# A preln transformer block on one core: the first maximum, the first exponentials and the last inner rows' low half moved ahead

## Chip, cores and metric

The kernel runs on one core of one Trainium2 chip. The metric is the device time of one execution in microseconds (us). All times of the program before are from three runs and from one profiled execution.

## What is computed

The input is x, 4 sequences of 1024 rows of 256 values. Attention with one head of width 256 and a causal mask, then a feed-forward layer with a shared network (inner width 704) and 8 experts (inner width 176), two of them for each row:

```python
x = x + attn(layernorm(x))
x = x + ffn(layernorm(x))
# attn(z): n = layernorm(z) * gamma + beta; q, k, v = n @ qkv
#   softmax(causal(q @ k.T / 16)) @ v @ o_proj + z
# ffn(y): (silu(y @ g.T) * (y @ u.T)) @ down.T * sigmoid(y @ sg.T)
#   + sum over the two likeliest experts of weight * expert(y)
```

## The kernel before

The 4096 rows are cut into 16 pairs of two row blocks of 128. One pair is one **slot**, s = 4 b + j, with b the sequence (0 to 3) and j the pair in it (0 to 3). A slot holds work of several pairs at once: the attention of its own pair, x's norm, transposes and projections of the next, the routing of the pair before, and the shared network of pair f = s - 3. Slots with f >= 0 are those "with a network". After slot 15 come a final slot, the experts' blocks and the sums, none of which the change touches.

All products of float32 are made in two parts: a value is split into a high half (ScalarE casts, names ending in _hi) and a low half (VectorE or GpSimd subtracts, _lo), and TensorE multiplies the parts three times (`products`).

Each engine runs its own program, written out by hand: the function `slot` of an engine lists its steps in order, and semaphores tie the engines together. There is no scheduler; the order in the text is the order of issue. An engine that waits holds back all that is behind it. The SyncE queue only issues DMAs and isn't touched.

The steps that matter here, by engine, with their lines in the profile:

- VectorE (DVE): `v_lo` L1200 (v's low half), `y_norm` L1256 (y's norm of the pair before, two instructions; waits for GpSimd's `y_pow` L1738), `row_max` L1207 and L1209 (maximum of the scores and its scaling; a = 0 or 1 for the two row blocks), `pT_lo` L1217, `x_norm` L1179 and L1184, `shared_sum` L1279, `route_c` L1347 to L1355, `y_rows` L1265, `split` L1400 (low half of an expert's weights; in slots 4, 5, 8, 9, 12, 13 it stands ahead of `attended(b, j, 0)`), `route_a` L1290, `unit_a` L1364 and `unit_b` L1376 (one of the network's six units; the latter gives h), `last_lo` L1390 (low half of the sixth unit's inner rows) and `attended` (reciprocal L1225, x1 L1233, statistics L1237 and L1241, L1246), which makes a pair's x after attention.
- ScalarE (ACT): `y_hi` L908 (cast of y's norm to float16), `exps` L895 (exponentials with their row sum), `p_T` L927, `y_T` L918, `x_gamma` L948, `x_hi` L959, `h_hi` L992, `v_hi` L972.
- GpSimd (POOL): `y_lo` L1745, `x_lo` L1730, `h_lo` L1752, `scatter` L1766.
- TensorE (PE): in a slot `qk` (L236, L540), `down` (L236, L561: two halves t = 0 and 1 of a down-projection), `transpose_p` L599, `transpose_y` L575, `transpose_x` L586, `pv`, `logits` L614, `unit` (L236, out bank), `q_proj`, `v_proj`. Where j < 2, `transpose_p(b, j, 0)` stands between the two halves of `down`; where j >= 2, it stands behind them and waits for both shared sums. `down` waits for `last_lo`. `unit` u waits for h of unit u - 2.

Of the kernel before, what the change touches and what calls it, by code (L numbers as in the profile page):

```python
# [53 lines left out]
def program(nc, x, wqT, wkT, wvT, wo, gamma_beta, router, wgu, wsd, w13, w2, out):  # L54
# [153 lines left out]
    def sem(name):  # L208
        if name not in sems:
            sems[name] = nc.alloc_semaphore(name)  # L210
        return sems[name]
# [127 lines left out]
    with nc.Block() as block:  # L339
# [546 lines left out]
        def _(act):  # L886
# [117 lines left out]
            def slot(b, j, last=False):  # L1004
                s = b * SLOTS + j
                f = s - 1 - LATE
                behind = s >= 1
                if f >= 0:
                    y_hi(b, j)
                if not last:  # L1010
                    exps(b, j, 0)
                if f >= 0:
                    if j < 2 and not last:
                        p_T(b, j, 0)
                    y_T(b, j)
                if last:
                    act.wait_ge(sem("pv_done"), 2 * NP)
                if not last:
                    if f < 0 or j >= 2:
                        p_T(b, j, 0)  # L1020
                    if s + 1 < NP:
                        x_gamma(b, j)
                        x_hi(b, j)
                    if f < 0:
                        turn(s, 0)
                        if behind:
                            y_hi(b, j)
                    exps(b, j, 1)
                    turn(s, 1)
                if behind and f < 0:  # L1030
                    y_T(b, j)
                if behind:
                    copy_lgT(b, j)
                if f >= 0:
                    unit_tanh(f, 0)
                if behind:
                    route_acts(b, j)
                if f >= 0:
                    unit_tanh(f, 1)
                    h_hi(f, 0)  # L1040
                if last:
                    w2_turn(0, 1)
                turn(s, 2)
                if not last:
                    p_T(b, j, 1)
                if f >= 0:
                    h_hi(f, 1)
                if f >= 0:
                    unit_tanh(f, 2)
                if f >= 0 and not last:  # L1050
                    h_hi(f, 2)
                if f >= 0:
                    unit_tanh(f, 3)
                if last:
                    h_hi(f, 2)
                if s + 1 < NP:
                    q_hi(b, j)
                if f >= 0:
                    h_hi(f, 3)
                    unit_tanh(f, 4)  # L1060
                    unit_tanh(f, 5)
                    h_hi(f, 4)
                    h_hi(f, 5)
                if last:
                    w2_turn(1, NE)
                if s + 1 < NP:
                    v_hi(b, j)
                if s in one_split:
                    split(one_split[s])
# [78 lines left out]
        def _(dve):  # L1148
# [53 lines left out]
            def row_max(b, j, a):  # L1202

                g = (b * SLOTS + j) * 2 + a
                n = (2 * j + a + 1) * P
                wait(dve, "qk_done", g + 1)
                dve.tensor_reduce(rmax[:, a:a + 1], scores[:, 0:n], AX.X, ALU.max).then_inc(sem("rmax_done"), 1)  # L1207
                wait(dve, "rmax_done", g + 1)
                ts(nmax[:, a:a + 1], rmax[:, a:a + 1], -SCALE, None, ALU.mult  # L1209
                   ).then_inc(sem("nmax_done"), 1)  # L1210
# [38 lines left out]
            def y_norm(b, j):  # L1249

                p = b * SLOTS + j - 1
                par, ring = (j + 1) % 2, (j + 3) % 4
                wait(dve, "ypow_done", p + 1)
                wait(dve, "y16lo_done", p)
                for t in range(2):
                    ins = ts(ny[:, t, :], x1[:, ring, t, :], mv2[:, par, t, 0:1], r2[:, par, t:t + 1],  # L1256
                             ALU.subtract, ALU.mult)
                ins.then_inc(sem("yn_done"), 1)
# [126 lines left out]
            def last_lo(f):  # L1385

                u = UNITS - 1
                at = Unit(f, u)
                wait(dve, "hhi_done", UNITS * (f + 1))
                tt(at.hT[0:64, 0, u, :], at.h32[64:P, :], at.hT[64:P, 0, u, :].bitcast(f32), ALU.subtract  # L1390
                   ).then_inc(sem("hlast_done"), 1)
# [15 lines left out]
            def slot(b, j):  # L1407
                s = b * SLOTS + j
                f = s - 1 - LATE
                behind, behind2 = s >= 1, s >= 2  # L1410
                v_lo(b, j - 1)
                if f < 0:
                    row_max(b, j, 0)
                    x_norm(b, j)
                    if behind:
                        y_norm(b, j)
                    for i in range(len(chunks_of(j, 0))):
                        pT_lo(b, j, 0, i)
                    turn(s, 0)
                    if behind2:  # L1420
                        route_c(b, j)
                    row_max(b, j, 1)
                    if behind:
                        y_rows(b, j)
                    turn(s, 1)
                else:
                    y_norm(b, j)
                    row_max(b, j, 0)
                    if f >= 1 and j >= 2:
                        shared_sum(f - 1, 0)  # L1430
                    if j < 2:
                        pT_lo(b, j, 0, 0)
                    if s + 1 < NP:
                        x_norm(b, j)
                    if f >= 1:
                        if j < 2:
                            shared_sum(f - 1, 0)
                        shared_sum(f - 1, 1)
                    route_c(b, j)
                    y_rows(b, j)  # L1440
                    if j >= 2:
                        for i in range(len(chunks_of(j, 0))):
                            pT_lo(b, j, 0, i)
                    row_max(b, j, 1)
                    if s - 1 in one_split:
                        split(one_split[s - 1])
                attended(b, j, 0)
                if behind:
                    route_a(b, j)
                    for u in range(2):  # L1450
                        if f >= 0:
                            unit_a(f, u)
                        route_b(b, j, 2 * u)
                        if f >= 0:
                            unit_b(f, u)
                        route_b(b, j, 2 * u + 1)
                for i in range(len(chunks_of(j, 1))):
                    pT_lo(b, j, 1, i)
                    if behind:
                        route_b(b, j, 4 + i)  # L1460
                turn(s, 2)
                if behind:
                    route_b(b, j, *range(4 + len(chunks_of(j, 1)), 6))
                    for u in (2, 3):
                        if f >= 0:
                            unit_a(f, u)
                        route_b(b, j, 2 * u + 2)
                        if f >= 0:
                            unit_b(f, u)
                        route_b(b, j, 2 * u + 3)  # L1470
                if s + 1 < NP:
                    q_lo(b, j)
                if s + 2 < NP:
                    x_stats(b, j)
                if behind:
                    route_b(b, j, 10)
                    if f >= 0:
                        unit_a(f, 4)
                    route_b(b, j, 11)
                    if f >= 0:  # L1480
                        unit_b(f, 4)
                    route_b(b, j, 12)
                    if f >= 0:
                        unit_a(f, 5)
                    route_b(b, j, 13)
                    if f >= 0:
                        unit_b(f, 5)
                if behind and j >= 1:
                    route_b(b, j, 14, 15)

                def between(i):
                    if behind and i < 3 and (j == 0 or i == 2):
                        route_b(b, j, 14 + i)
                    if f >= 0 and i == 2 and j < 2:
                        last_lo(f)

                if f >= 0 and j >= 2:
                    last_lo(f)
                attended(b, j, 1, between)

            def regions_end():
# [431 lines left out]
```

## Time and profile before

| | us |
|---|---|
| runs, median of 3 (lowest, highest) | 646.39 (646.1, 648.35) |
| the profiled execution | 646.43 |
| its span | 644.7 |
| busy in it: PE | 576.3 |
| DVE | 509.3 |
| ACT | 297.8 |
| POOL | 303.3 |

The profiled execution's own time is 1.7 us more than its span. The mean granted clock of TensorE is 0.968 of full speed. Busy shares are averages over the whole span; which engine sets the end of a slot is read from its timeline: a bracket behind a row gives the idle time of the engine ahead of it and what ended it. Starts can lie up to 0.1 us before the end of the row above, as instructions of one engine overlap.

### The profile page before, as it was taken

To read this page: it belongs to the slowest core of one execution; us is meant where nothing else is said; L and a number is where in the kernel's file an instruction comes from. 1 tells how busy PE (TensorE), PEld (TensorE's weight loads), DVE (VectorE), ACT (ScalarE), POOL (GpSimd) and SP (SyncE) were. 2 spreads that over 40 slices of the span, in tenths; PEclk is the share of its full clock that TensorE was granted. 3 is DMA by queue.
4 is the path that set the end of the run, shared out by engine and by line. 5 is a ranking of instruction groups with operands and counts; after the bars stand their busy time and mean duration, and the time that the engine had idled before them with its cause. 6 is when DMAs were issued, how large, how long until landed. Compare 5 with 4: busy or idle time off the path is not lost. (4 is left out here: it accounts for less than half of the span.)

```text
span 644.7 us, 14990 instructions
## 1 busy us (share of the span) xinstructions
PE 576.3 (89%) x4467; PEld 534.4 (83%) x4467; DVE 509.3 (79%) x1725; ACT 297.8 (46%) x711; POOL 303.3 (47%) x429
## 2 busy tenths in 40 slices
PE   5767689989999989999988999966999999999987
PEld 4647589879999889899987999855899999999982
DVE  4768778889787779797888987776688888888795
ACT  2453364553544545445454453333455555555421
POOL 3323343644525446344364454265255555565632
PEclk9678899999999989999999999997899999999989
DMA  5215530220110202102011012134675555554398
GB/s 182 58 31 168 172 96 2 89 69 22 67 34 34 82 9 89 44 25 66 9 59 39 13 52 77 41 98 115 185 226 158 141 165 146 150 164 133 109 385 339
DMA packets 46100, 66.74 MB, mean 104 GB/s; under 512 B 6224, under 2 KB 33360, under 8 KB 45904
## 3 DMA queue, kind: packets, MB, share of 16 engines
q1 hardware_dynamic: 39504, 47.97, 24.9%
q0 software_dynamic: 6528, 17.90, 7.7%
q8 instruction: 39, 0.64, 0.4%
q14 instruction: 29, 0.24, 0.1%
HBM read 36.40 MB, written 30.50 MB: 104 GB/s over the span
## 5 line engine op out<-in xcount | busy, mean ns | idle before, releaser
L236 PE MATMUL bank<-yT,wG 128*128 128x256 f32 x924 | 122.4, 285 | 7.0 <-DVE h L1376 6.5
L236 PEld LDWEIGHTS bank<-yT,wG 128*128 128x128 f32 x924 | 113.9, 190 | 10.4 <-issue 9.7
L1872 POOL DMA_INDIRECT exp_tab<-eo,rows x72 | 70.9, 984 | 30.4 <-issue 26.3
L236 PE MATMUL probsT<-wE,rT 128*128 x432 | 82.4, 327 | 0.5 <-ACT rT L1098 0.5
L1766 POOL DMA_INDIRECT row_tab<-y,di x64 | 62.8, 981 | 17.6 <-issue 17.5
L236 PEld LDWEIGHTS probsT<-wE,rT 128*128 128x128 f32 x432 | 69.4, 191 | 0.7 <-issue 0.7
L1752 POOL TENSOR_TENSOR hT<-h,hT 128x256 fp32r<-128x256 f32 x68 | 50.1, 743 | 38.3 <-ACT hT L992 37.8
L236 PE MATMUL probsT<-wS,hT 128*128 128x256 f32 x420 | 58.5, 293 | 9.7 <-issue 6.8
L992 ACT ACTIVATE hT<-h 128x256 fp32r<-128x256 f32 x84 | 35.0, 417 | 61.6 <-DVE h L1376 61.4
L236 PEld LDWEIGHTS probsT<-wS,hT 128*128 128x128 f32 x420 | 54.0, 197 | 10.8 <-issue 10.7
L1730 POOL TENSOR_TENSOR xT<-xg,xT 128x512 fp32r<-128x512 f32 x16 | 21.3, 1331 | 87.0 <-ACT xT L959 87.0
L236 PE MATMUL scores<-xT,qT 128*128 128x512 f32 (+2 forms) x288 | 61.6, 359 | 0.1
L236 PE MATMUL bank<-vp,pT 128*128 128x256 f32 x432 | 59.5, 289 | 0.9 <-DVE pT L1217 0.9
L236 PEld LDWEIGHTS bank<-vp,pT 128*128 128x128 f32 x432 | 54.8, 194 | 1.5 <-DVE pT L1217 1.5
L1108 ACT ACTIVATE eth<-probsT 128x176 f32<-128x176 f32 x72 | 22.9, 318 | 66.7 <-PE probsT L236 66.7
L236 PEld LDWEIGHTS scores<-xT,qT 128*128 128x128 f32 x288 | 48.6, 194 | 6.0 <-DVE qT L1193 0.2
L1098 ACT ACTIVATE rT<-scores 128x512 fp32r<-128x512 f16 x72 | 43.0, 598 | 6.8 <-PE scores L792 6.3
L981 ACT ACTIVATE th<-bank 128x256 f32<-128x256 f32 x84 | 31.8, 379 | 29.7 <-PE bank L236 29.6
L1364 DVE SCALAR_TENSOR_TENSOR th<-th,bank 128x256 f32<-128x256 f32 x84 | 34.9, 415 | 11.7 <-ACT th L981 10.9
L236 PE MATMUL bank<-w2s,ehT 128*128 x216 | 43.6, 310 | 0.1
L1376 DVE SCALAR_TENSOR_TENSOR h<-th,bank 128x256 f32<-128x256 f32 x84 | 35.4, 422 | 6.7 <-POOL hT L1752 4.2
L1652 DVE TENSOR_SCALAR eo<-bank,rows 128x256 f32<-128x256 f32 x72 | 34.8, 484 | 3.4 <-PE bank L823 1.1
(220 smaller groups left out, 1251.7 us busy)
## 6 DMA issues: line engine op xcount, KB each, us to landing
rows<-row_tab SPq DMA_DIRECT2D x72, 129.0 KB, 2.2
cx<-exp_tab SPq DMA_DIRECT2D x32, 256.0 KB, 5.7
x_in<-x SPq DMA_DIRECT2D x16, 256.0 KB, 3.4
xs_tab<-x SPq DMA_DIRECT2D x16, 256.0 KB, 2.2
acc<-xs_tab SPq DMA_DIRECT2D x16, 256.0 KB, 3.3
out<-acc SPq DMA_DIRECT2D x16, 256.0 KB, 4.6
stage<-w SPq DMA_DIRECT2D x8, 352.0 KB, 3.3
stage<-wgu SPq DMA_DIRECT2D x4, 352.0 KB, 5.2
```

The costliest lines, as they stand in the source:

```text
L236: ins = pe.matmul(dst, lhs(a), rhs(b), start=first and n == 0, stop=last and n == 2)
L981: act.activation(at.th[0:m, :], at.g[0:m, 0:256], ACT.Tanh, scale=0.5).then_inc(sem("th_done"), 1)
L992: act.activation(at.hT[q0:P, 0, u, :], at.h32[q0:P, :], ACT.Copy).then_inc(sem("hhi_done"), 1)
L1098: act.activation(rT[:, v, :, :, :].rearrange("p h k n -> p (h k n)"), banks[v].bitcast(f16)[:, 0:512], ACT.Copy, scale=1.0 / UP).then_inc( ...
L1108: act.activation(eth[:, u % 2, :], banks[2 + u % 2][:, 0:FE], ACT.Tanh, scale=0.5).then_inc(sem("eth_done"), 1)
L1364: stt(a, at.th[0:m, :], 1.0, at.g[0:m, 0:256], ALU.add, ALU.mult).then_inc(sem("ha_done"), 1)
L1376: stt(at.h32[P - m:P, :], at.th[P - m:P, :], 0.5, up, ALU.mult, ALU.mult).then_inc(sem("h_done"), 1)
L1652: ts(eo[:, r % EO, :], banks[6 + r % 2][:, 0:D], rows[:, r, :].bitcast(f32)[:, D + 1:D + 2], None, ALU.mult).then_inc(sem("eo_done"), 1)
L1730: pool.tensor_tensor(xT[:, 1, :, c:c + 2 * P], xg[:, :, :], xT[:, 0, :, c:c + 2 * P].bitcast(f32), ALU.subtract).then_inc(sem("xlo_done"), 1)
L1752: pool.tensor_tensor(at.hT[:, 1, u, :], at.h32, at.hT[:, 0, u, :].bitcast(f32), ALU.subtract).then_inc(sem("hlo_done"), 1)
L1766: pool.indirect_dma_start(out=row_tab, out_offset=bass.IndirectOffsetOnAxis(ap=di[:, par, k, t:t + 1], axis=0), in_=y16[:, par, k, t, :].b ...
L1872: pool.indirect_dma_start(out=exp_tab, out_offset=bass.IndirectOffsetOnAxis(ap=rows[:, u, :].bitcast(i32)[:, D:D + 1], axis=0), in_=eo[:, ...
```

## The change

In the slots with j = 0 or 1 and a network, VectorE takes the first maximum (and its scaling) ahead of y's norm, ScalarE the first exponentials ahead of y's cast, and VectorE the sixth unit's low half ahead of `attended(b, j, 1)` where it stood inside it. In slots without a network nothing moves: VectorE's maximum was already first there, and ScalarE's cast stood behind the exponentials. TensorE, GpSimd and SyncE keep their order.

```diff
--- before.py
+++ after.py
@@ -1005,9 +1005,11 @@
                 s = b * SLOTS + j
                 f = s - 1 - LATE
                 behind = s >= 1
+                if j < 2 and not last:
+                    exps(b, j, 0)
                 if f >= 0:
                     y_hi(b, j)
-                if not last:
+                if j >= 2:
                     exps(b, j, 0)
                 if f >= 0:
                     if j < 2 and not last:
@@ -1424,8 +1426,11 @@
                         y_rows(b, j)
                     turn(s, 1)
                 else:
+                    if j < 2:
+                        row_max(b, j, 0)
                     y_norm(b, j)
-                    row_max(b, j, 0)
+                    if j >= 2:
+                        row_max(b, j, 0)
                     if f >= 1 and j >= 2:
                         shared_sum(f - 1, 0)
                     if j < 2:
@@ -1491,10 +1496,8 @@
                 def between(i):
                     if behind and i < 3 and (j == 0 or i == 2):
                         route_b(b, j, 14 + i)
-                    if f >= 0 and i == 2 and j < 2:
-                        last_lo(f)
-
-                if f >= 0 and j >= 2:
+
+                if f >= 0:
                     last_lo(f)
                 attended(b, j, 1, between)
```

VectorE at the start of slot 9, where v's low half is followed by y's norm and the first maximum; before:

```order
L1200 TENSOR_TENSOR vp<-bank,vp 128x512
L1256 TENSOR_SCALAR ny<-x_58,mv_85,r_89 128x256 x2
L1207 TENSOR_REDUCE rmax<-scores 128x1
L1209 TENSOR_SCALAR nmax<-rmax 128x1
L1217 TENSOR_TENSOR pT<-probsT,pT 128x384
L1179 TENSOR_SCALAR nx<-x_in,mv_84,r_87 128x256 x2
```

and with the change:

```order
L1202 TENSOR_TENSOR vp<-bank,vp 128x512
L1209 TENSOR_REDUCE rmax<-scores 128x1
L1211 TENSOR_SCALAR nmax<-rmax 128x1
L1258 TENSOR_SCALAR ny<-x_58,mv_85,r_89 128x256 x2
L1219 TENSOR_TENSOR pT<-probsT,pT 128x384
L1181 TENSOR_SCALAR nx<-x_in,mv_84,r_87 128x256 x2
```

The maximum and its scaling (rmax, nmax) have moved ahead of y's norm (ny).

VectorE at the end of slot 8, around x after attention (x_58, the L1233 of before) and the low half of the sixth unit (64x256, out hT); before:

```order
L1376 SCALAR_TENSOR_TENSOR h_64<-th,bank 64x256
L1225 RECIPROCAL rinv<-rsum 128x1
L1319 COPY y_61<-vtmp 128x4
L1320 TENSOR_SCALAR sg<-tg 128x2
L1321 TENSOR_TENSOR mk<-one 128x16
L1322 COPY cum<-cum 128x8
L1233 SCALAR_TENSOR_TENSOR x_58<-bank,rinv,xz 128x256
L1324 TENSOR_TENSOR cum<-cum,mk 128x8
L1237 BN_STATS st<-x_58 128x6
L1326 TENSOR_TENSOR cum<-cum,mk 128x8
L1390 TENSOR_TENSOR hT<-h_64,hT 64x256
L1240 MEMSET idle_dve 128x1
```

and with the change:

```order
L1378 SCALAR_TENSOR_TENSOR h_64<-th,bank 64x256
L1392 TENSOR_TENSOR hT<-h_64,hT 64x256
L1227 RECIPROCAL rinv<-rsum 128x1
L1321 COPY y_61<-vtmp 128x4
L1322 TENSOR_SCALAR sg<-tg 128x2
L1323 TENSOR_TENSOR mk<-one 128x16
L1324 COPY cum<-cum 128x8
L1235 SCALAR_TENSOR_TENSOR x_58<-bank,rinv,xz 128x256
L1326 TENSOR_TENSOR cum<-cum,mk 128x8
L1239 BN_STATS st<-x_58 128x6
L1328 TENSOR_TENSOR cum<-cum,mk 128x8
L1242 MEMSET idle_dve 128x1
```

The row hT<-h_64,hT has moved from behind the statistics to ahead of the reciprocal, and everything of x after attention stands behind it.

ScalarE at the start of slot 8, before:

```order
L972 ACTIVATE vp<-bank 128x512
L1075 ACTIVATE wE<-stage 128x704
L908 ACTIVATE y_61<-ny 128x2x256
L895 ACTIVATE p_52,rsum<-scores,nmax 128x128
L927 ACTIVATE pT<-probsT 128x128
L918 ACTIVATE yT<-bank 128x1024
L948 ACTIVATE xg<-bank,gam 128x256 x2
```

and with the change:

```order
L972 ACTIVATE vp<-bank 128x512
L1077 ACTIVATE wE<-stage 128x704
L895 ACTIVATE p_52,rsum<-scores,nmax 128x128
L908 ACTIVATE y_61<-ny 128x2x256
L927 ACTIVATE pT<-probsT 128x128
L918 ACTIVATE yT<-bank 128x1024
L948 ACTIVATE xg<-bank,gam 128x256 x2
```

The exponentials (p_52,rsum) now stand ahead of the cast of y (y_61).

## Rows read from the trace of the kernel before

**Rows 1.** Who waited for whom; us in total, times, longest us.

```profile
PE probsT L599 <- ACT p L895: 7.5, 6, 3.0
```

**Rows 2.** Timeline, TensorE, slot 8; start us, us, engine, line, out<-in [idle before <-releaser].

```profile
211.79 0.40 PE L561 MATMUL probsT<-wS,hT 128*128 128x256 f32 x2
...
212.99 0.33 PE L599 MATMUL probsT<-identf,p 128*128 128x128 f32 x1 [0.79 <-ACT p L895]
...
222.24 3.05 PE L236 MATMUL bank<-yT,wG 128*128 128x256 f32 x24 [0.28 <-DVE h L1376]
```

**Rows 3.** Timeline, VectorE, slot 8; last row slot 12.

```profile
210.46 0.69 DVE L1200 TENSOR_TENSOR vp<-bank,vp 128x512 fp32r<-128x512 f32 x1
...
211.19 0.73 DVE L1256 TENSOR_SCALAR ny<-x,mv,r 128x256 f32<-128x256 f32 x2
...
211.84 0.28 DVE L1207 TENSOR_REDUCE rmax<-scores 128x1 f32<-128x128 f32 x1
...
212.16 0.15 DVE L1209 TENSOR_SCALAR nmax<-rmax 128x1 f32<-128x1 f32 x1
...
213.93 0.73 DVE L1179 TENSOR_SCALAR nx<-x_in,mv,r 128x256 f32<-128x256 f32 x2
...
218.06 0.88 DVE L1400 TENSOR_TENSOR wE<-stage,wE 128x704 fp32r<-128x704 f32 x1
...
322.64 0.88 DVE L1400 TENSOR_TENSOR wE<-stage,wE 128x704 fp32r<-128x704 f32 x1
```

**Rows 4.** Timeline, ScalarE, slot 8.

```profile
211.96 0.63 ACT L908 ACTIVATE y<-ny 128x512 f16<-128x512 f32 x1 [1.20 <-DVE ny L1256]
...
212.49 0.35 ACT L895 ACTIVATE p<-scores,nmax 128x128 f32<-128x128 f32 x1
```

**Rows 5.** Timeline, GpSimd, slots 8 (two rows), 9, 10 and 12.

```profile
212.66 1.17 POOL L1745 TENSOR_TENSOR y<-ny,y 128x512 f16<-128x512 f32 x1 [1.51 <-ACT y L908]
...
218.67 1.43 POOL L1730 TENSOR_TENSOR xT<-xg,xT 128x512 fp32r<-128x512 f32 x1 [4.84 <-ACT xT L959]
...
243.69 1.30 POOL L1730 TENSOR_TENSOR xT<-xg,xT 128x512 fp32r<-128x512 f32 x1 [5.58 <-ACT xT L959]
...
263.26 1.17 POOL L1745 TENSOR_TENSOR y<-ny,y 128x512 f16<-128x512 f32 x1 [1.51 <-ACT y L908]
...
323.25 1.44 POOL L1730 TENSOR_TENSOR xT<-xg,xT 128x512 fp32r<-128x512 f32 x1 [4.85 <-ACT xT L959]
```

**Rows 6.** Timeline, VectorE, end of slot 8 and slot 9.

```profile
232.29 0.16 DVE L1225 RECIPROCAL rinv<-rsum 128x1 f32<-128x1 f32 x1
...
233.81 0.42 DVE L1390 TENSOR_TENSOR hT<-h,hT 64x256 fp32r<-64x256 f32 x1
...
235.47 0.74 DVE L1256 TENSOR_SCALAR ny<-x,mv,r 128x256 f32<-128x256 f32 x2 [0.22 <-POOL r L1738]
...
236.12 0.55 DVE L1207 TENSOR_REDUCE rmax<-scores 128x1 f32<-128x384 f32 x1
...
243.94 1.79 DVE L1400 TENSOR_TENSOR wE<-stage,wE 128x704 fp32r<-128x704 f32 x1
```

**Rows 7.** Timeline, ScalarE, end of slot 8.

```profile
232.29 0.41 ACT L992 ACTIVATE hT<-h 64x256 fp32r<-64x256 f32 x1 [0.77 <-DVE h L1376]
```

**Rows 8.** Timeline, VectorE, slot 10.

```profile
263.75 1.16 DVE L1179 TENSOR_SCALAR nx<-x_in,mv,r 128x256 f32<-128x256 f32 x2
```

**Rows 9.** Timeline, TensorE, slot 5 (first row) and slot 9.

```profile
130.06 2.02 PE L236 MATMUL probsT<-wS,hT 128*128 128x256 f32 x15 [1.78 <-issue]
...
234.34 3.12 PE L236 MATMUL probsT<-wS,hT 128*128 128x256 f32 x15 [1.77 <-issue]
...
237.68 0.77 PE L599 MATMUL probsT<-identf,p 128*128 128x128 f32 x3
...
248.77 3.05 PE L236 MATMUL bank<-yT,wG 128*128 128x256 f32 x24 [0.84 <-DVE h L1376]
```

**Rows 10.** Stretch of 2 us; busy PE, PEld, DVE, ACT, POOL, granted clock, DMA share, GB/s.

```profile
236.00:238.00 2.00, 2.00 (x11) 1.97 (x11) 0.82 (x3) 1.30 (x3) 1.05 (x1) 0.50 0.00 0
```

## Prediction, made before the changed kernel was run

> **What bounds the kernel now.** I read the chain of waits first, then each engine's own line in order of time for one slot of each kind that the change touches. A slot is s = 4b + j. The edit acts in the six slots with j = 0 or 1 and a network: 4, 8, 12 and 5, 9, 13. [rows 1] shows the wait it aims at: TensorE stands 7.5 us in all, six times, until ScalarE has written the exponentials. The longest, 3.0 us, lies in slot 0, outside the change; the other 4.5 are 0.79 us each in slots 4, 8, 12 and 1.04 each in 5 and 13. The span is 644.7 us and the profiled execution 646.43 us, 0.04 above the median of the three runs, so the sum may stand against either.
>
> Slot 8 stands for j = 0. TensorE [rows 2] issues the last matmul group of the first down-projection half at 211.79, idles 0.79 us, and transposes the exponentials at 212.99; at 222.24 it waits again, 0.28 us, now for a product h of VectorE. VectorE [rows 3] runs v's low half (to 211.15), y's norm (0.73 us), the first maximum and its scaling (to 212.31); later x's norm at 213.93 and the weight split at 218.06. ScalarE [rows 4] casts y (0.63 us) ahead of the exponentials, which start at 212.49; TensorE follows 0.50 us later. GpSimd [rows 5] makes y's low half at 212.66 (1.17 us) and x's low half at 218.67 (1.43 us).
>
> What decides the sum is a collision between VectorE and GpSimd. In slot 9 GpSimd's x-low starts at 243.69, and VectorE's weight split, 0.25 us later at 243.94, takes 1.79 us where it takes 0.88 in slot 8 [rows 3, 5, 6]: it ends 0.74 us after GpSimd's end (244.99). In slot 8 the split starts 0.61 us ahead of x-low, and it is GpSimd that is stretched (1.43 instead of 1.30) [rows 3, 5]. The same with x's norm: started under y-low in slot 10 it takes 1.16 us instead of 0.73 and ends 0.48 after y-low's end [rows 5, 8]. So who starts first keeps its time, the other waits.
>
> **The change, part by part.** Nothing is added or removed, no DMA moves, and TensorE's order stays; all is a matter of when things are ready.
>
> *First maximum and exponentials earlier, j = 0.* The maximum no longer waits for y's norm. It starts as v-low ends, at 211.07 instead of 211.84; the scaled maximum at 211.39; the exponentials no longer stand behind y's cast and start at 211.58 instead of 212.49, 0.91 earlier; TensorE could transpose at 212.08, about when it is free (212.03) [rows 2, 3, 4]. First term at this place: -0.92 us, in each of three slots, if nothing later holds TensorE.
>
> Something later does. y's norm now starts at 211.46, y's cast at 212.23 and y-low at 212.93 instead of 212.66, ending at 214.10. VectorE reaches x's norm at about 213.3, inside y-low; by [rows 8] it then ends 0.48 after y-low, at 214.57, where today it ends at 214.66 [rows 3]. So TensorE gains 0.92 but VectorE's line only 0.09, and the split starts at 217.97. x-low, fed by TensorE's and ScalarE's line, moves the whole 0.92, from 218.67 to 217.76. The order of the two turns over: x-low leads by 0.2 us, runs 1.30 (to 219.06), and the split ends at 219.81 instead of 218.94. In slot 9 TensorE's waiting matmul (248.77) comes 3.04 us after the split's end (245.73) [rows 6, 9]; so in slot 8 it comes at 222.85 instead of 222.24. **Term: +0.6 us in place of -0.92.** TensorE has then been idle there for 0.28 + 0.92 + 0.6 = 1.8 us. In slot 4 the same working gives +0.6 and x-low a lead of 0.2. Slot 12 is the tight one: y's norm waits 0.22 us for GpSimd there, as in slot 9's row, so the maximum gains more and y's cast is only 0.1 late; x's norm gains 0.26 and x-low 0.94. The split starts at 322.38 and x-low at 322.31 [rows 3, 5], a lead of 0.07. Taken: +0.6 there too, together +1.8; bounds for one slot -0.9 and +0.9.
>
> No row shows a collision with a lead under 0.25 us; by the rows alone 0.07 could fall either way, and slot 12 would then be worth -0.5 and not +0.6. The Trainium skill, SBUF - State Buffer, section Who interferes with whom, says that whichever of the two engines issues first holds the shared port pair for its whole instruction and the other fully blocks, when VectorE's instruction is in a two-port mode or has two inputs in SBUF; by that any lead is enough and the sum stays with +0.6.
>
> *First maximum earlier, j = 1.* In slot 9 the maximum starts at 236.12, and without y's norm and the 0.22 us in which that waits for GpSimd it would start at 235.17, 0.95 earlier [rows 6].
>
> *Last lo half ahead of x.* In j = 0 it now stands ahead of the reciprocal, at 232.29. It needs ScalarE's high half, which ends at 232.70 [rows 7], so VectorE waits 0.4 us and runs it at 232.73 instead of 233.81. TensorE's down-projection of slot 9, which follows it today at 234.34 after 1.77 us idle [rows 9], starts at 233.26. The reciprocal moves from 232.29 to 233.19, 0.90 later, less the 0.46 that the low half no longer takes behind x: v-low and all behind it come 0.4 later. Net at the first exponentials of j = 1: -0.95 + 0.4 = -0.55, and TensorE waits for just these (the 1.04 us of slots 5 and 13). So the down-projection's earlier start is only a longer wait behind it (1.5 us). The later parts of this slot keep their order: both the split and x-low move 0.55, the 0.84 us wait at 248.77 stays. **Term: -0.55 in slots 5 and 13.** In slot 9 the granted clock was 0.50 (1.2 GHz) at 236 to 238 [rows 10] after the 1.77 us gap; the transposes and what follows start some 0.3 later for that. With the gap at 0.7 I take this back: -0.85. Sum -1.95; bounds -0.35 and -1.0 for a slot.
>
> In j = 1 the low half has nothing to wait for, and moving it 0.42 us forward [rows 6] lets slots 6, 10, 14 start the down-projection up to 0.42 earlier; but there TensorE next waits for VectorE's second shared sum, whose line keeps its length. Term 0; bounds -0.4 and +0.1 each.
>
> *The clock.* In three slots the change makes a 1.8 us gap of TensorE (at 222.24 and its like), as long as the 1.77 us gaps of today's slots 5, 9, 13, of which one was followed by a fall of the clock. The fall cost 1.10 us on fifteen matmuls (3.12 against 2.02) and 0.25 on the next two [rows 9, 10]; slot 5 with the same gap has the 2.02. One in three, three times: +1.35; bounds 0 and 4.05.
>
> **Sum:** +1.8 - 1.95 + 0 + 1.35 = +1.2; 646.43 + 1.2 = 647.6. TensorE is never idle between 222.24 and 232.5, and nothing behind the slots has a fixed time of its own, so I let every term reach the end.
>
> **The rivals.** *B, the split keeps its lead.* x's norm is held by y-low, but x-low loses the race, by shifts of 0.1 to 0.2 us that I misjudge. Then VectorE's line brings -0.3 to -0.5 per j = 0 slot, no long gap arises, and the time is 646.43 - 1.1 - 1.95 = 643.4. For it: leads of 0.2, 0.2 and 0.07 us. Against: both starts hang on rows of fixed durations. One or two slots only: between 643.4 and 647.6.
>
> *C, no collision at all.* x's norm isn't held, since y's cast comes off ScalarE early enough or the maximum is later. Then j = 0 gives -0.8 each and the time is 642.1. Against: y-low would have to end 0.8 us sooner.
>
> *D, slower, by the clock.* The price is 1.35 us for each fall, the places are the 1.8 us gap ahead of the third network unit in slots 4, 8, 12 and the 1.5 us gap ahead of the transposes in 5, 9, 13. From three falls on it is measurable: 646.43 - 0.15 + 4.05 = 650.3. For it: all gaps are near the length of the one that was followed by a fall. Against: two of three such gaps were not.
>
> **How the numbers follow.** A measurement of this kernel tells some 0.5% (3.2 us) from no change. A, the forecast with zero to two falls, all or two of three splits held: 0.57, at 645.5 to 649.2. B: 0.20, half of it below 643.2. C: 0.10, faster. D: 0.13, slower. So faster 0.20, same 0.67, slower 0.13. The range 643.2 to 650.0 leaves out C and the outer part of D and of B.
>
> **What would show it.** The chain of waits has lost TensorE's wait for the exponentials in j = 0 and keeps some 1.5 us each in j = 1. In slots 4, 8, 12 the split takes 1.8 instead of 0.88 us, starts after x-low, and TensorE idles some 1.8 us before the third unit; x's norm there takes over 1.2 us. In 5, 9, 13 the down-projection idles 0.7 us. Wrong would be: splits of 0.88 us in j = 0 (B); x's norm of 0.73 us there (C); a granted clock of 0.5 in more than two of the six stretches (D).

## The result and the profile after

The changed kernel takes 643.06 us (median of 17 runs, 641.24 to 646.44), the kernel before 646.10 beside it on the same chip (17 runs, 644.43 to 649.88): a ratio of 0.9948, 95% interval 0.9934 to 0.9962. That is 3.0 us less, where 1.2 more was forecast, and just outside the forecast range (643.2 to 650.0). The profiled execution took 641.88 us with a span of 640.1 and a mean granted clock of 0.978; over the 17 runs that clock averages 0.972.

Two waits of TensorE: its transposes (L599) for ScalarE's exponentials, and its network matmuls for VectorE's h (us in total, times, longest):

```profile
PE probsT L599 <- ACT p L895: 8.5, 4, 3.8
PE bank L236 <- DVE h L1378: 11.1, 10, 2.0
```

The exponentials are waited for four times instead of six [rows 1]: the three waits of j = 0 are gone, and those of j = 1 stand at 1.54 to 1.55 us, now also in slot 9, where the kernel before showed none. The wait for h stood at 6.5 us before. Slots 8 and 9 on TensorE (start us, us, engine, line, operation, then idle before and its releaser):

```profile
207.41 1.58 PE L236 MATMUL bank<-wV,xT 128*128 128x256 f32 x12
...
211.75 0.33 PE L599 MATMUL probsT<-identf,p 128*128 128x128 f32 x1
...
222.53 3.05 PE L236 MATMUL bank<-yT,wG 128*128 128x256 f32 x24 [1.81 <-DVE h L1378]
...
226.83 2.26 PE L236 MATMUL bank<-yT,wG 128*128 128x256 f32 x18
...
229.64 1.58 PE L236 MATMUL bank<-wV,xT 128*128 128x256 f32 x12
...
232.73 2.02 PE L236 MATMUL probsT<-wS,hT 128*128 128x256 f32 x15 [0.37 <-issue]
...
236.52 0.55 PE L599 MATMUL probsT<-identf,p 128*128 128x128 f32 x3 [1.54 <-ACT p L895]
```

VectorE and GpSimd in slot 8 of the changed kernel:

```profile
210.74 0.28 DVE L1209 TENSOR_REDUCE rmax<-scores 128x1 f32<-128x128 f32 x1
...
211.14 0.74 DVE L1258 TENSOR_SCALAR ny<-x,mv,r 128x256 f32<-128x256 f32 x2
...
212.95 1.32 DVE L1181 TENSOR_SCALAR nx<-x_in,mv,r 128x256 f32<-128x256 f32 x2
...
217.66 1.83 DVE L1402 TENSOR_TENSOR wE<-stage,wE 128x704 fp32r<-128x704 f32 x1
...
225.37 0.42 DVE L1378 SCALAR_TENSOR_TENSOR h<-th,bank 128x256 f32<-128x256 f32 x1 [0.24 <-POOL hT L1755]
...
231.30 0.42 DVE L1378 SCALAR_TENSOR_TENSOR h<-th,bank 64x256 f32<-64x256 f32 x1
```

```profile
212.62 1.17 POOL L1748 TENSOR_TENSOR y<-ny,y 128x512 f16<-128x512 f32 x1 [1.80 <-ACT y L908]
...
217.44 1.31 POOL L1733 TENSOR_TENSOR xT<-xg,xT 128x512 fp32r<-128x512 f32 x1 [3.65 <-ACT xT L959]
218.71 0.85 POOL L1766 TENSOR_TENSOR idle<-half 128x2 f32<-128x2 f32 x1
219.72 1.04 POOL L1769 DMA_INDIRECT row_tab<-y,di  x1 [0.17 <-issue]
...
224.58 1.44 POOL L1755 TENSOR_TENSOR hT<-h,hT 128x256 fp32r<-128x256 f32 x2
```

All of the predicted collision between VectorE and GpSimd is there: x's norm takes 1.32 us under y-low, x-low leads the split by 0.22, the split takes 1.83, TensorE stands 1.81 us before the third unit. Slots 4 and 12 show the same (splits of 1.80 and 1.87, gaps of 1.77 and 1.82). And still these slots lose almost nothing. What I had not read in the trace of before are three places of its slot 8, on TensorE:

```profile
207.73 1.58 PE L236 MATMUL bank<-wV,xT 128*128 128x256 f32 x12
...
226.62 2.69 PE L236 MATMUL bank<-yT,wG 128*128 128x256 f32 x18
...
229.86 1.57 PE L236 MATMUL bank<-wV,xT 128*128 128x256 f32 x12
```

on VectorE:

```profile
226.05 0.42 DVE L1376 SCALAR_TENSOR_TENSOR h<-th,bank 128x256 f32<-128x256 f32 x1 [1.22 <-POOL hT L1752]
...
231.83 0.43 DVE L1376 SCALAR_TENSOR_TENSOR h<-th,bank 64x256 f32<-64x256 f32 x1
```

and on GpSimd:

```profile
220.06 0.19 POOL L1763 TENSOR_TENSOR idle<-half 128x2 f32<-128x2 f32 x1
220.42 1.04 POOL L1766 DMA_INDIRECT row_tab<-y,di  x1 [0.17 <-issue]
...
225.27 1.44 POOL L1752 TENSOR_TENSOR hT<-h,hT 128x256 fp32r<-128x256 f32 x2
```

Before the change VectorE waits 1.22 us for GpSimd late in the slot: for the low half of the first unit, whose h the third unit's h overwrites. That low half stands in GpSimd's queue behind x-low, a two-element operation and four scatters. TensorE's row of 18 matmuls takes 2.69 us there and 2.26 after, with the same work in it: 0.43 us of waiting lie inside a merged row, with no bracket. Read in narrow windows, most of them stand ahead of the sixth unit: two matmuls there start at 227.99 and 228.35, 0.36 us apart instead of some 0.12, just after VectorE's h of the fourth unit (227.78, 0.42 us long) has ended at 228.20.

I count a slot from the first matmul of v's projection to that of the next slot, the wV rows above. Measured from there, in slot 8:

| | before | after | difference |
|---|---|---|---|
| third unit starts on TensorE | 14.51 | 15.12 | +0.61 |
| GpSimd's x-low starts | 10.94 | 10.03 | -0.91 |
| GpSimd's first low half starts | 17.54 | 17.17 | -0.37 |
| VectorE's h of the third unit | 18.32 | 17.96 | -0.36 |
| next slot's v projection | 22.13 | 22.23 | +0.10 |
| VectorE's h of the last unit | 24.10 | 23.89 | -0.21 |

So the third unit begins 0.61 us later, as forecast, but what stands behind it had been waiting for GpSimd and is ready 0.36 earlier. GpSimd's -0.37 is the -0.91 of x-low, -0.12 for its shorter run (1.31 for 1.43), and +0.66 for the two-element operation, 0.85 us instead of 0.19, which now meets the split: it is issued as x-low ends, and it ends 0.07 us after the split (219.56 and 219.49).

The same count for each pair of slots, j = 0 and j = 1 together, gives -0.97 (4 and 5), -1.05 (8 and 9) and -0.92 (12 and 13); with the slots between them, 4 to 14 take 2.6 us less, near the 3.0 of the medians. Of the -1.05, some 0.27 us is the clock's: slot 9 took 26.78 us before, with its fall [rows 10], where slots 5 and 13 took 26.51 and 26.52. Outside these slots the profiles differ too, where no edit acts. Slot 3 was 1.2 to 1.5 us longer than in the profile of before in all thirteen later ones: there the granted clock was 1.00 from 82 to 86 us in the profile of before, and 0.62 and 0.52 in the two stretches of 2 us in that of the change; each of the others has such a fall in slot 3. What follows the start of slot 15 took 256.8 us before and 254.3 with the change, and 253.5 to 256.8 in the others. I leave both out of the account.

### The profile page after: what moved, and what is told of

It reads as the page before. It is cut to its first block and busy times, and to the rows that moved or that the text cites. A ratio compares the mean times of both kernels' runs of the same rounds, so it can differ in the third digit from the quotient of the medians.

```text
span 640.1 us, 14990 instructions
## 1 busy us (share of the span) xinstructions
PE 571.0 (89%) x4467; PEld 530.7 (83%) x4467; DVE 512.6 (80%) x1725; ACT 298.7 (47%) x711; POOL 305.7 (48%) x429
## 5 line engine op out<-in xcount | busy, mean ns | idle before, releaser
L236 PE MATMUL probsT<-wE,rT 128*128 x432 | 81.0, 323 | 0.0
L236 PEld LDWEIGHTS probsT<-wE,rT 128*128 128x128 f32 x432 | 68.1, 188 | 0.1
L895 ACT ACTIVATE p<-scores,nmax 128x128 f32<-128x128 f32 (+7 forms) x32 | 23.8, 743 | 36.5 <-DVE nmax L1211 36.5
```

Of the source, the lines that this page charges most:

```text
L236: ins = pe.matmul(dst, lhs(a), rhs(b), start=first and n == 0, stop=last and n == 2)
L895: act.activation(p32[:, 0:n * P], scores[:, 0:n * P], ACT.Exp, bias=nmax[:, a:a + 1], scale=SCALE, accum_out=rsum[:, a:a + 1]).then_inc(se ...
```

## The experiments

Theory G, formed after the result: in the slots with j = 0 GpSimd's queue (x-low, scatters, first low half) sets the end, not the split. Rival K: the falls of TensorE's clock decide. Rival N: nothing hangs on that queue, and the earlier exponentials alone pay. Twelve kernels ran, each with the kernel before beside it; a ratio is to that kernel. The diffs below are against the kernel before unless said otherwise. The table at the end of this section gives the pairs of slots.

**The two parts apart.** Maximum and exponentials moved, last low half left where it was:

```diff
@@ VectorE, slot
+                    if j < 2:
+                        row_max(b, j, 0)
                     y_norm(b, j)
-                    row_max(b, j, 0)
+                    if j >= 2:
+                        row_max(b, j, 0)
@@ ScalarE, slot
+                if j < 2 and not last:
+                    exps(b, j, 0)
                 if f >= 0:
                     y_hi(b, j)
-                if not last:
+                if j >= 2:
                     exps(b, j, 0)
```

> The maximum and the exponentials moved, the last low half left inside attended. Theory G (the changed kernel's slots 4, 8, 12 end earlier since GpSimd's scatter and low halves follow x-low): slots 5, 9, 13 lose the 0.4 us that the low half costs ahead of x, so the exponentials there come 0.95 earlier than before; 1.1 us below the changed kernel, ratio to before 0.993. Theory K (the gain comes from fewer clock falls, because the low half ahead of x shortens the 1.77 us gap): without it the gap is back, and this kernel is 1 to 2 us slower than the changed one, ratio 0.997 or above.

642.84 us, ratio 0.9963 (0.9943 to 0.9982), between the 0.993 that G forecast and the 0.997 of K. In the profile the pairs take 1.45 to 1.49 us less, as G has it; in j = 1 nothing waits for exponentials any more, and TensorE idles 1.45 us before the down-projection.

The last low half moved, the rest as before:

```diff
@@ VectorE, slot
-                    if f >= 0 and i == 2 and j < 2:
-                        last_lo(f)
...
-                if f >= 0 and j >= 2:
+                if f >= 0:
                     last_lo(f)
                 attended(b, j, 1, between)
```

> Only the last low half moved ahead of x. Theory G: in slots 5, 9, 13 the gap ahead of the down-projection falls from 1.77 to 0.4 us and the wait for the exponentials grows from 1.04 to about 2.8, because v-low and all behind it come 0.4 us later: +1.2 us in all plus 0.1 in each of slots 6, 10, 14, ratio 1.002. Theory K: fewer clock falls outweigh this, ratio 0.998 or below.

648.34 us, ratio 1.0056 (1.0040 to 1.0073). This part alone is a loss: slots 5 and 13 take 0.39 and 0.35 us more, slot 9 1.40 with a clock fall. It is more than the 1.002 that G forecast. K forecast 0.998 or below from fewer falls; the shorter gap brought no higher clock (0.967 on average against 0.971 for the kernel before beside it). The down-projection starts earlier (0.70 us idle), and all of it is a longer wait for the exponentials, slot 9 on TensorE:

```profile
238.78 0.90 PE L599 MATMUL probsT<-identf,p 128*128 128x128 f32 x3 [2.50 <-ACT p L895]
```

By the slots of the profiles the full change would be better by 0.4 to 0.5 us a pair without this part. The medians don't show that (0.9963 against 0.9948, overlapping intervals). The longer idle time before the down-projection that comes with leaving it out may cost falls of the clock in some runs: the granted clock of the 12 runs averages 0.970 against 0.972 for the change. That points this way, but doesn't show where in the kernel it is lost.

**j = 0 alone and j = 1 alone**, maximum and exponentials (`if j == 0:` or `if j == 1:` in place of `if j < 2:` in the diff above):

> The kernel before with the maximum and the exponentials moved ahead in j = 0 alone (slots 4, 8, 12); j = 1 and the last low half as before. Theory G: splits of 1.8 us behind x-low, TensorE's 1.8 us gap at the third unit, but h of the third unit waits 0.2 instead of 1.2 us for GpSimd, so these slots gain 0.1 to 0.5 us each, together -0.3 to -1.5, ratio 0.998 to 0.9995. My recorded step (the later split is carried to the slot's end): +0.6 each, +1.8, ratio 1.003. Theory K: a clock fall behind a 1.8 us gap adds 1.5 us each where one comes.

644.73 us, ratio 0.9976 (0.9959 to 0.9992). Slots 4 and 5 together -0.46, 8 and 9 -0.53, and 12 and 13 +1.09: that pair has a clock fall of 1.4 to 1.5 us behind its 1.8 us gap, without which it would be near -0.4 (an estimate). The splits take 1.8 us, TensorE stands 1.77 to 1.80 us, and the slots don't get longer by it. My recorded +0.6 a slot is refuted here by itself. Most of the gain lies in the next slot (-0.32 us in slot 5): VectorE's last h comes earlier and TensorE's idle time before the down-projection shrinks from 1.77 to 1.45.

> The kernel before with the maximum and the exponentials moved ahead in j = 1 alone (slots 5, 9, 13). Both theories: the exponentials of these slots and all behind them come 0.95 us earlier; each of the three slots gains 0.95 to 1.0 us, slots 4, 8, 12 nothing; sum -2.9 us, ratio 0.9955. If the parts of the change are additive, this and the run with j = 0 alone (0.9976, about -0.45 us per sequence without the clock fall in slot 12) make -1.3 to -1.45 per sequence, as both together showed.

642.78 us, ratio 0.9969 (0.9957 to 0.9981). Slots 5 and 13 -0.97 and -0.98, slots 4, 8, 12 within 0.02: the 0.95 us of [rows 6], all of it. Slot 9 shows 0.00, because its clock fell where the profile of before also had a fall [rows 10]; there the fall had partly been hidden in the wait for the exponentials. With j = 0 alone this adds to -1.4 a pair, what both together showed.

**Only VectorE's half of the move.** The maximum ahead of y's norm, ScalarE's order as before:

> The kernel before with VectorE's first maximum ahead of y's norm for j = 0 and 1, ScalarE's order as before: it still casts y ahead of the exponentials, and y's norm now comes later. In my working the y cast then starts 0.39 us later (212.23 instead of 211.84) and the exponentials behind it 0.37 later. Theory G: TensorE waits 1.1 to 1.2 us for the exponentials in slots 4, 8, 12 instead of 0.79, x-low doesn't come early, and the slots lose 0.2 to 0.4 us each in all six; sum +1.2 to +2.4, ratio 1.002 to 1.004. Rival: the exponentials keep their start, ratio 1.000.

649.36 us, ratio 1.0070 (1.0042 to 1.0098), over the expected 1.004. TensorE waits 0.88, 1.07 and 0.88 us for the exponentials in slots 4, 8, 12 and 1.26 in 5 and 9. The slots 4 to 14 explain 1.4 us of the 4.2; six runs spread from 646.16 to 651.53 us, and the profiled one was near the lower end (646.40). The three runs above 650 us had a granted clock of 0.958 to 0.961, the two below 647 one of 0.966 and 0.976, so a part of the rest goes with the clock; which gap costs it stays open. That the slots get longer and not shorter does show that here the maximum brings its time only if ScalarE's queue lets the exponentials ahead of the cast.

**GpSimd's queue delayed in the changed kernel.** Small chained clears of an unused buffer ahead of the scatters, four of them, then ten (diff against the changed kernel):

```diff
@@ GpSimd, slot
+                if f >= 0 and j == 0:
+                    for n in range(10):
+                        wait(pool, "late", 10 * (b - 1) + n)
+                        pool.memset(r_in[:, :, :], 0.0).then_inc(sem("late"), 1)
                 if behind2:
                     scatter(b, j)
```

> The changed kernel with four chained writes of GpSimd into an unused tile ahead of the scatter in slots 4, 8, 12, some 0.8 us in all by the row of a small GpSimd instruction (0.19). Theory G: GpSimd's low half for the third unit comes that much later and h and TensorE wait for it; +0.5 to +0.8 us a slot, about +2 us, ratio to before 0.998. If GpSimd's queue isn't what gave the time back in j = 0: no change, 0.995.

643.50 us, ratio 0.9980 (0.9966 to 0.9995). The four clears were too weak to tell: they run beside the split, where the two-element operation had waited anyway, so the scatters came only 0.28 us later, slots 4 and 8 were unchanged (-0.14 and +0.09), and the +1.47 of slot 12 is a clock fall. The ratio is the 0.998 that G forecast, but slots 4 and 8 don't show it, so the run speaks for neither theory.

> The changed kernel with ten small chained clears of an unused buffer ahead of GpSimd's scatters in slots 4, 8, 12 (the run with four of them moved the scatters by only 0.28 us). From that run a clear takes 0.155 us, so ten take 1.55 us; what is hidden behind the split stays hidden, so the scatters and GpSimd's low half of the first h go some 1.2 us later than in the changed kernel. Theory G (the gain in slots 4, 8, 12 comes from GpSimd's queue, which reaches the low half earlier): VectorE's h of the third unit waits 1.4 us instead of 0.24, and the slot ends 0.6 to 0.8 us later (slack 0.79 us: 1.22 of wait cost TensorE 0.43 before); slots 4, 8, 12 together +1.8 to +2.4 us against the changed kernel, about 645.5 us, ratio to before 1.000 to 1.002. Rival N (nothing hangs on that queue, the gain comes from the exponentials): no change against the changed kernel, ratio 0.995.

646.79 us, ratio 1.0026 (1.0008 to 1.0043). Slots 4, 8, 12 take +0.73, +0.90, +0.77 where the changed kernel had -0.08, +0.10, -0.01: 0.8 us each, from a delay of GpSimd alone, with no clock fall in slots 4 to 14. With ten clears, GpSimd, VectorE and TensorE in slot 8:

```profile
219.88 1.66 POOL L1805 MEMSET r_in<- 128x20 f32 x10
221.55 0.19 POOL L1766 TENSOR_TENSOR idle<-half 128x2 f32<-128x2 f32 x1
```

```profile
227.87 0.42 DVE L1378 SCALAR_TENSOR_TENSOR h<-th,bank 128x256 f32<-128x256 f32 x1 [1.54 <-POOL hT L1755]
```

```profile
228.44 2.67 PE L236 MATMUL bank<-yT,wG 128*128 128x256 f32 x18 [0.29 <-DVE h L1378]
```

VectorE's wait for the low half is back, 1.54 us, and the row of 18 matmuls takes 2.67 us again. This gives the whole gain of the change away, and it refutes rival N.

**GpSimd's queue shortened in the kernel before.** Two of the four scatters behind the low halves of the first two units, j = 0 only (the argument that lets `scatter` issue two of its four isn't shown):

```diff
@@ GpSimd, slot
+                cut = f >= 0 and j == 0
                 if behind2:
-                    scatter(b, j)
+                    scatter(b, j, (0,) if cut else (0, 1))
                 if f >= 0:
                     for u in range(UNITS - 2):
                         h_lo(f, u)
+                        if cut and u == 1:
+                            scatter(b, j, (1,))
```

> The kernel before with one edit: in slots 4, 8, 12 GpSimd issues only two of its four scatters ahead of the low halves of the first two units, the other two behind them. Theory G: VectorE's wait of 1.22 us for GpSimd's low half goes, TensorE's hidden 0.43 us wait with it: -0.4 us in each of slots 4, 8, 12, together -1.2 to -1.4 us, ratio 0.998. Rival N (TensorE doesn't feel that wait): per-slot change within 0.1 us, ratio 1.000.

642.62 us, ratio 0.9946 (0.9927 to 0.9965), where G forecast 0.998: as much as the whole change, with VectorE's, ScalarE's and TensorE's orders untouched. Slots 4, 8, 12 take 0.52 to 0.59 us less, and 5 and 13 0.34 and 0.32 less, which I hadn't counted from TensorE's 0.43. Slot 8 and the start of 9 on TensorE:

```profile
227.38 2.26 PE L236 MATMUL bank<-yT,wG 128*128 128x256 f32 x18
...
234.36 1.90 PE L236 MATMUL probsT<-wS,hT 128*128 128x256 f32 x14 [1.45 <-issue]
```

2.26 us for the 18, and no wait of VectorE for GpSimd in the stretch: this is the limit that the change moves as a side effect, shown alone.

**The split out of the collision.** VectorE's split of j = 0 and 1 right behind y's norm, in the changed kernel and in the kernel before (same diff):

```diff
@@ VectorE, slot
+                    if s - 1 in one_split and j < 2:
+                        split(one_split[s - 1])
                     if j < 2:
                         pT_lo(b, j, 0, 0)
...
-                    if s - 1 in one_split:
+                    if s - 1 in one_split and j >= 2:
                         split(one_split[s - 1])
                 attended(b, j, 0)
```

> The changed kernel with the weight split of slots 4, 5, 8, 9, 12, 13 moved behind y's norm, into VectorE's idle time ahead of pT-low, so that it no longer meets x-low. Theory G: the splits take 0.88 instead of 1.8 us, TensorE's wait of 1.8 us ahead of the third unit falls under 0.5 in slots 4, 8, 12 and that of 0.84 in 5, 9, 13 goes: -0.6 and -0.84 a slot, 3 to 4.3 us below the changed kernel, ratio to before 0.988 to 0.990. If the collision were only hidden work, no change from the changed kernel (0.995).

636.98 us, ratio 0.9876 (0.9851 to 0.9900). The pairs take 2.47 to 2.59 us less. Slot 8 on VectorE and TensorE:

```profile
210.38 0.89 DVE L1402 TENSOR_TENSOR wE<-stage,wE 128x704 fp32r<-128x704 f32 x1
```

```profile
219.58 3.05 PE L236 MATMUL bank<-yT,wG 128*128 128x256 f32 x24 [0.27 <-DVE h L1378]
```

The split takes 0.89 again, the 1.8 us gaps and the 0.84 us waits of j = 1 are gone, and VectorE's wait for GpSimd is back at 1.09 us in slot 8.

> The kernel before with one edit: VectorE's weight split of j = 0 and 1 stands behind y's norm, ahead of the low halves of the probabilities. Theory G: in slots 5, 9, 13 the collision of split and x-low goes and with it TensorE's wait of 0.84 us: -0.8 each; in slots 4, 8, 12 the wait for the exponentials stays and the second wait for GpSimd's low half sets the end: 0 to -0.3. Sum -2.4 to -3.3 us, ratio 0.995 to 0.9965. Rival (it is the earlier exponentials that pay in the version of the change with the early split, which stood at 0.9876): 0 to -0.5 us in all.

643.21 us, ratio 0.9961 (0.9945 to 0.9977). Slots 5 and 13 -0.67 and -0.68, slots 4, 8, 12 -0.13 to -0.23; slot 9 has a clock fall. The split alone pays what its collision in j = 1 cost, and in j = 0 little, since GpSimd sets that end.

**Combinations.** Maximum and exponentials moved, low half left, early split; then the same with GpSimd's scatters halved as above:

> The kernel before with the first maximum and exponentials moved as in the change, the last low half left where it was, and VectorE's weight split of j = 0 and 1 behind y's norm. From the runs so far: -1.2 us in each of slots 4, 8, 12 (as the change with the early split), -1.3 to -1.7 in each of 5, 9, 13 (0.4 more than there, which is what the moved last low half costs the exponentials of j = 1). Sum -7.5 to -8.6 us, ratio 0.9865 to 0.9885. If the down-projection's longer gap (1.45 us instead of 0.7) is followed by clock falls, 1.1 to 1.5 us less for each.

639.45 us, ratio 0.9921 (0.9890 to 0.9952), less than hoped. Slots 5 and 13 give -0.36 and -0.39 instead of some -1.6 (the -1.25 of split_early and the 0.4 of the low half), each with a clock fall behind the 1.78 us idle time before the down-projection. Stretches of 2 us (busy PE, PEld, DVE, ACT, POOL, granted clock, DMA share, GB/s):

```profile
132.00:134.00 2.00, 2.00 (x11) 2.00 (x11) 1.50 (x4) 1.30 (x3) 0.56 (x1) 0.50 0.00 0
...
336.00:338.00 2.00, 2.00 (x11) 2.00 (x11) 1.84 (x5) 1.29 (x3) 0.19 (x1) 0.50 0.00 0
```

By this a stretch at half speed (1.2 GHz) costs some 1.25 us a time, an estimate. The moved low half, a loss of 0.4 us a pair by its order, shortens just this idle time (0.69 in split_early, where no stretch of slots 4 to 14 fell).

> As no_lo_split_early, and GpSimd's last two scatters of slots 4, 8, 12 behind the low halves of the first two units. The early split brought the wait of VectorE for GpSimd's low half back to 1.09 us; theory G: it goes, and with it 0.5 us in each of slots 4, 8, 12 and 0.3 in each of 5, 9, 13, as in the kernel before with this edit alone: -2.4 us more, ratio 0.983 to 0.985. Rival: the edit pays nothing beside the others, ratio as no_lo_split_early.

635.46 us (633.60 to 635.53), ratio 0.9849 (0.9833 to 0.9864): the fastest of all, 1.0% under the changed kernel by the ratios. The pairs take 3.51 to 3.63 us less, and no clock fall is in them; the profiled execution is the fastest run, at a clock of 0.973, and the other four had 0.962 to 0.965. Against split_early that is another 1.0 us a pair, 0.4 of it the low half left in place; against the pair 8 and 9 of no_lo_split_early, which no fall disturbed, GpSimd's order pays 0.67 us here, where it paid 0.9 alone.

Time of each pair of slots against the profile of before, us, and the starts of stretches in slots 4 to 14 with a granted clock of 0.5 to 0.6:

| kernel | ratio | 4+5 | 8+9 | 12+13 | clock falls |
|---|---|---|---|---|---|
| before | | | | | slot 9 |
| the change | 0.9948 | -0.97 | -1.05 | -0.92 | none |
| max_exps_only | 0.9963 | -1.45 | -1.49 | -1.46 | none |
| lo_only | 1.0056 | +0.40 | +1.38 | +0.33 | 9 |
| max_exps_j0 | 0.9976 | -0.46 | -0.53 | +1.09 | 12 |
| max_exps_j1 | 0.9969 | -0.97 | -0.02 | -0.98 | 9 |
| max_without_exps | 1.0070 | +0.34 | +0.21 | +0.73 | 13 |
| gpsimd_late | 0.9980 | -0.89 | -0.98 | +0.50 | 12 |
| gpsimd_late2 | 1.0026 | +0.15 | +0.05 | +0.17 | none |
| gpsimd_order | 0.9946 | -0.93 | -1.10 | -0.88 | none |
| split_early | 0.9876 | -2.47 | -2.59 | -2.50 | none |
| before_split_early | 0.9961 | -0.90 | -0.40 | -0.81 | 9 |
| no_lo_split_early | 0.9921 | -1.58 | -2.96 | -1.60 | 5, 13 |
| no_lo_split_gpsimd | 0.9849 | -3.51 | -3.63 | -3.54 | none |

## Why the prediction was wrong, step by step

*The collision in j = 0* was right in its mechanism and its sizes: x's norm held by y-low, the order of split and x-low turned over in all three slots, also in slot 12 with the lead I called tight (x-low leads by 0.20), the third unit +0.61 later. Of the Trainium skill, SBUF — State Buffer, section Who interferes with whom, two statements can be checked on these rows. Whoever issues first keeps the shared port pair: a lead of 0.20 us was enough. And a VectorE instruction with two SBUF inputs contends with GpSimd's reads, not with its writes: the two-element addition took 0.85 us behind the split, while in gpsimd_late2 the clears began at 219.88 under a split that ran to 220.70 (ten took 1.66 us; the four of gpsimd_late, all of them under a split, took 0.62). The trace agrees with both.

*"I let every term reach the end", with +0.6 for each of slots 4, 8, 12* is the step that failed. I took TensorE for the limit of the slot's second half since its line showed no idle bracket between 222.24 and 232.5. It was not: 0.43 us of waiting lay inside a merged row, and VectorE's 1.22 us wait for GpSimd, with its bracket, stood on a line that I had read only for norms, splits and maxima. x-low's 0.92 us, which I had worked out and used for the race with the split, also moves forward the four scatters and the low half behind it in the same queue. The term is +0.10 in slot 8 and -0.32 in the slot after it (j = 0 alone: -0.46 for slots 4 and 5, and without the clock's part -0.26 for 8 and 9 and some -0.36 for 12 and 13), so about -0.4 for each sequence instead of +0.6: 3.0 us over three, of the 4.2 us between forecast and measurement. That it is GpSimd's queue is shown in both directions (gpsimd_late2, gpsimd_order).

*j = 1, -0.55* was right. From the last h of slot 4 to the transposes of slot 5 it was 5.80 us (127.55 to 133.35) and is 5.22 (127.67 to 132.89); slots 8 and 9 have the 5.22 too (231.30 to 236.52). The two parts alone give -0.97 and +0.37. The 0.3 us taken back for slot 9's clock was right too (0.27 by the lengths of slots 5, 9 and 13 before). The 0.7 us idle time was 0.37, because j = 0 had brought the last h forward as well; the 1.5 us wait behind it is 1.54.

*Slots 6, 10, 14*: 0 forecast, +0.07 to +0.11 measured.

*The clock, +1.35,* is the other term that missed. The price was right: 1.4 to 1.5 us for a fall behind the 1.8 us gap. The count was not. Of fifteen such gaps before the third unit, in five profiles, two were followed by a fall; of fifteen gaps of 1.77 to 1.79 us before the down-projection, in the profiles that have them (before among them), six were. I took the rate of the second place for the first. The change also removes all three gaps of the second place (its idle time there is 0.37 us), for which I had counted the 0.3 us of slot 9; none of its profile's stretches in slots 4 to 14 fell. With those rates the term for the new gaps would be about 3 x 0.13 x 1.4 = +0.5 instead of +1.35, an estimate from few gaps. What the clock adds to the 3.0 us of the medians isn't shown: its average was 0.972 with the change and 0.969 to 0.971 for the kernel before in the later rounds.

*The rivals.* None named GpSimd's low half. B's number (643.4) comes near the measured one, but through splits of 0.88 us that did not happen: a number that fits is no proof of its mechanism. D (three falls or more) did not occur in the slots of the profile.

With -0.4 instead of +0.6 for j = 0, and -1.95 for j = 1 as forecast, the same sum gives -3.15 us, and +0.27 for slots 6, 10, 14 makes it -2.9, without a term for the new gaps; the three pairs and these slots measured -2.67, and the medians -3.0. The agreement with the medians is in part chance, since they hold the clock's falls outside the account too.

## What to carry to other kernels

Before a delay is carried to the end of a stage, follow every engine that meets the bottleneck's line behind it, and compare equal groups of matmuls with each other: 2.69 against 2.26 us for the same eighteen was a wait without a bracket. When an operation moves on an in-order queue, list all that stands behind it there; here, in j = 0, the four scatters and the low half behind x-low set the end of the slot, and not the split that the forecast followed. And the collision of split and x-low was mended by moving the split, whose place was free, to a stretch in which GpSimd does not read; on top of this change that brought another 1.5 us for each pair of slots.

## What the runs showed of the hardware

I had not expected that a gap of nearly the same length is followed by a clock fall so differently: 2 of 15 gaps of 1.75 to 1.82 us before the third unit, 6 of 15 gaps of 1.77 to 1.79 us before the down-projection, none of 12 waits of 1.53 to 1.55 us before the transposes, and none of 12 gaps of 1.44 to 1.52 us before the down-projection; of lo_only's three waits of 2.50 us one was. What sets it is open. A fall cost 1.4 to 1.5 us in slot 12, some 1.25 in slots 5 and 13, and 0.27 in slot 9 of the kernel before, where TensorE next had to wait anyway. An addition of two elements took 0.85 us instead of 0.19 on GpSimd when it met a split on VectorE: even so small a read waited.
